# Moving eight per-row multiplies from VectorE to ScalarE, and half of the Q/K weight loads from GpSimd's DMA queue to SyncE's

**Trace summary.** One profiled execution on the slowest core, in us unless ns is written; L12 is line 12 of the kernel. 1 busy time (PEld: TensorE's weight loads), 2 busy tenths in 40 slices (PEclk: granted clock), 3 DMA queues, 4 the chain that ended last, 5 costly groups with the idle time before them and its releaser, 6 DMA issues.

```text
span 3169.7 us, 28891 instructions; the slowest of 8 cores (3149.3 to 3169.7 us)
## 1 busy us (share of the span) xinstructions
PE 1660.1 (52%) x8174; PEld 836.3 (26%) x8174; DVE 1234.2 (39%) x2293; ACT 647.7 (20%) x1196; POOL 240.6 (8%) x400
## 2 busy tenths in 40 slices
PE   0046546564655656555656565555655565653232
PEld 0022222322232323222232223232322222232121
DVE  1012426262615253352626262525335262624433
ACT  0012222212221212222222222221222222220000
POOL 0110000000010100001000101010000100000100
PEclk6576778686777877777868687787777687876555
DMA  7782344545352543434454545253443434433476
GB/s 130 105 205 97 108 167 140 173 139 173 127 176 89 173 140 124 155 110 159 137 173 140 172 133 179 86 181 125 131 162 113 153 126 146 140 120 97 141 243 210
DMA packets 156945, 459.23 MB, mean 145 GB/s; under 512 B 14197, under 2 KB 26486, under 8 KB 146294
## 3 DMA queue, kind: packets, MB, share of 16 engines
q1 hardware_dynamic: 101046, 243.46, 24.4%
q0 software_dynamic: 46528, 146.82, 16.3%
q10 hardware_dynamic: 9216, 67.11, 5.8%
HBM read 432.17 MB, written 58.72 MB: 155 GB/s over the span
## 4 chain that ended last, share of the span: by engine, by line
PE 35%; DVE 20%; DMA 16%; ACT 15%; issue 10%; POOL 2%; DVEq 1%; ACTq 1%; POOLq 0%; SPq 0%
DMA wp<-wproj_bf 6%; PE PA L572 6%; DMA wqkvg_bf<-wqkvg 4%; PE PA L506 4%; PE PB L506 4%; PE PA L759 3%; PE PC L382 3%; PE PB L759 3%; PE PC L572 3%; DMA outT<-out_sb 3%; ACT v_sb L582 2%; PE PD L572 2%; DVE gst L697 2%; DVE gst L694 2%; POOL xp_sb L773 2%
## 5 line engine op out<-in xcount | busy, mean ns | idle before, releaser
L572 PE MATMUL PA<-wnb,lnx_sb 128*128 128x512 bf16 x1024 | 337.6, 414 | 49.5 <-ACT v_sb L582 27.6
L371 DVE TENSOR_TENSOR ao_sb<-qs_sb 128x1024 bf16<-128x1024 bf16 x64 | 44.3, 693 | 778.9 <-ACT qs_sb L368 778.9
L572 PE MATMUL PC<-wnb,lnx_sb 128*128 128x512 bf16 x512 | 213.7, 417 | 237.5 <-ACT v_sb L582 212.0
L759 PE MATMUL PA<-ggT_sb,wp 128*128 128x256 bf16 x1024 | 238.6, 322 | 135.9 <-DMA wp<-wproj_bf 109.6
L506 PE MATMUL PA<-wnb,lnx_sb 128*128 128x512 bf16 x512 | 172.1, 421 | 174.0 <-DMA wnb<-wqkvg_bf 158.9
L759 PE MATMUL PB<-ggT_sb,wp 128*128 128x256 bf16 x1024 | 239.1, 322 | 23.2 <-ACT pe_sc L770 23.2
L572 PE MATMUL PD<-wnb,lnx_sb 128*128 128x512 bf16 x512 | 211.7, 413 | 14.9 <-ACT v_sb L582 6.6
L453 POOL DMA_DIRECT2D wnb<-wqkvg_bf x192 | 104.0, 543 | 1442.3 <-PE PB L506 947.6
L506 PE MATMUL PB<-wnb,lnx_sb 128*128 128x512 bf16 x512 | 167.1, 411 | 3.4 <-ACT qbf L517 3.4
L759 PEld LDWEIGHTS PA<-ggT_sb,wp 128*128 128x128 bf16 x1024 | 106.2, 114 | 202.2 <-issue 176.4
L773 POOL TENSOR_TENSOR xp_sb<-pe_sc,x 128x256 f32<-128x256 f32 x128 | 92.6, 723 | 837.8 <-ACT pe_sc L770 824.1
(11 more groups left out here) (216 smaller groups left out, 2706.7 us busy)
## 6 DMA issues: line engine op xcount, KB each, us to landing
wp<-wproj_bf SPq DMA_DIRECT2D x256, 512.0 KB, 6.0
wnb<-wqkvg_bf SPq DMA_DIRECT2D x192, 512.0 KB, 5.4
wnb<-wqkvg_bf POOLq DMA_DIRECT2D x192, 512.0 KB, 5.7
x<-xt ACTq DMA_DIRECT2D x16, 1024.0 KB, 4.9
tab<-tabs ACTq DMA_DIRECT2D x16, 1024.0 KB, 7.0
xp<-xp_sb ACTq DMA_DIRECT2D x16, 1024.0 KB, 5.9
x<-xp POOLq DMA_DIRECT2D x16, 1024.0 KB, 9.2
outT<-out_sb ACTq DMA_DIRECT2D x16, 1024.0 KB, 5.1
```

The source lines that it names most:

```text
L371: S.op("vector", lambda E, a=a, b=b: E.tensor_tensor(xsq_fl[:, a:b], xbf_fl[:, a:b], xbf_fl[:, a:b], ALU.mult), reads=[xbf_fl[:, a:b]], wr ...
L572: S.op("tensor", lambda E, m=m, k=k, P=P, wb=wb: E.matmul(P, lnx_sb[:, k, m * 128:(m + 1) * 128], wb[:, k % 4, :], start=(k == 0), stop=(k ...
L759: S.op("tensor", lambda E, vtp=vtp, sub=sub, vt=vt, f=f, P=P, fo=fo: E.matmul(P[:, fo:fo + C], wp_sb[vtp % 4][:, sub, f * 128:(f + 1) * 12 ...
```

**Timings so far.**

| | before |
|---|---|
| time, median of 3 runs | 3209.63 us (3164.3 to 3232.59) |
| the profiled execution's own time | 3171.38 us |
| its span, slowest core | 3169.7 us (cores 3149.3 to 3169.7) |
| TensorE matmul busy | 1660.1 us, 52% |
| VectorE busy | 1234.2 us, 39% |
| ScalarE busy | 647.7 us, 20% |
| GpSimd busy | 240.6 us, 8% |
| chain that ended last | PE 35%, DVE 20%, DMA 16%, ACT 15%, issue 10% |

**Computes.**

```python
x = x + retention(layernorm(x), W_qkv, W_g, W_proj, decay)   # 8 heads, d 1024, v 2048
u = layernorm(x)
# expert layer on u
mu = mean(u); var = var(u)
z = (u - mu) * rsqrt(var + EPS) * ln_g + ln_b
z_sent = mean(z, axis=tokens)
z_bn = (z_sent - bn_mean) * rsqrt(bn_var + EPS) * bn_g + bn_b
probs = softmax(z_bn @ Wr + br); idx = argmax(probs); gate = probs[idx]
y = relu(z @ W_down[idx] + b_down[idx]) @ W_up[idx] + b_up[idx]
x = x + y * gate
```

**Modification.** The eight multiplies by `ln_g` in `b1_rest` are done by ScalarE's activation with a scale per partition in place of VectorE's tensor_scalar. `qk_pre`, which loads the Q/K weights of the next chunk, issues all eight loads from SyncE, where four came from GpSimd. The loads of the value and gate weights stay as they are.

```diff
     def qk_pre(c):
         for nb0 in (0, 2):
-            qk_bufs[(c, nb0)] = load_pair_bufs(nb0, q2="gpsimd")
+            qk_bufs[(c, nb0)] = load_pair_bufs(nb0)
...
         for k in range(KF):
-            S.op("vector", lambda E, k=k: E.tensor_scalar(
-                out_sb[:, k, :], out_sb[:, k, :], lng[:, k:k + 1], None, ALU.mult),
+            S.op("scalar", lambda E, k=k: E.activation(
+                out_sb[:, k, :], out_sb[:, k, :], AF.Copy, scale=lng[:, k:k + 1]),
                 reads=[out_sb[:, k, :], lng[:, k:k + 1]], writes=[out_sb[:, k, :]])
```

**Outcome.** Slower: a run takes 3.0% more time than it did.

| | before | after |
|---|---|---|
| time, median of 10 runs each | 3178.13 us (3164.3 to 3232.59) | 3269.14 us (3259.23 to 3282.79) |
| ratio after to before | | 1.0297, 95% interval 1.0272 to 1.0321 |
| span of the profiled execution | 3169.7 us | 3271.1 us |

The change made the kernel slower by 2.97%, which is 94.4 us on 3178.13 us; the medians differ by 91.0 us. The ten runs of before have a lower median than the three that were known ahead of the prediction.

What follows compares the result with a forecast made beforehand. Bound by a serial hand-over among ScalarE, VectorE and TensorE around the second layer norm's scaling, not an engine's total. 3209.6 + 88 (78 in 13 chunks, 7, 3) - 6 gave about 3290 us, leaned to 3285 us; range 3230 to 3325 us.

Steps and rivals of the forecast that it cites:

- The multiplies ended in slack on VectorE, and stand on the path on ScalarE, 4.5 us a turn.: Second layer norm's scaling: eight multiplies between ScalarE's transpose drains and cast, 0.56 us apiece, 4.5 us in each of 13 chunks.
- The reduction now ends later than the first cast and holds up the second, 1.5 us a turn.: VectorE's 2286 ns reduction, queued behind the multiplies, ends about 1.5 us after the first cast, delaying square and second cast.
- Chunk 14 pays 7 us, the last two stretches 3 us.: End of the kernel: chunk 14, with no cast to hide the reduction, adds some 7 us; the last two stretches together 3 us.
- The loads pay only at the start, 6 us.: Q/K weight loads moved to SyncE: issued earlier in chunk 0, still sharing DMA engines with casts, they gain 6 us, not 20.
- The rival: ScalarE's multiplies overlap the wait for TensorE's transposes, the start gains 20 us: about 3205 us; no chance of its own given.

**Why the prediction was right.**

The measured 3269.14 us lie in the forecast range of 3230 to 3325 us, and the forecast loss of over 2% came: the ratio is 1.0297 (1.0272 to 1.0321). The mechanism was right too; how near the time came is in part luck (see below, under the absolute time).

**The main cause.** In these traces ScalarE runs its instructions in the order in which they were recorded. The change put eight multiplies between its last drain of the transposes and its first cast of the next input, a stretch where TensorE waits for ScalarE, and the casts start only when the multiplies are done, 4.70 us later. TensorE's idle time ahead of the layer norm statistics rose from 159.1 to 237.9 us, 78.8 of the 94 us. Three runs show the cause. With only the multiplies moved the ratio was 1.0301 (1.0266 to 1.0337), against 0.9994 (0.9968 to 1.0019) with only the weight loads moved. With the whole change, but the multiplies placed in a slot where ScalarE had sat idle for 7.86 us, the ratio was 1.0020 (0.9985 to 1.0055) and the idle time 159.3 us. What cost was the place, not the engine.

**"The multiplies ended in slack on VectorE, and stand on the path on ScalarE, 4.5 us a turn."** Right, and the size nearly so: 4.70 us from the first start to the last end, and 58.6 us in 13 turns from the group norm to the cast, 4.5 us each. One multiply measured 506 ns, and they started 0.60 us apart; the prediction had taken 0.56 us, from the 381 ns of a plain copy of that shape plus the hand-over. The Trainium skill, "ScalarE: Activation LUTs", section "What ACT_TABLE_LOAD costs", gives 186 ns + 0.833 ns for each column with an immediate scale and bias, and about 93 ns more for each operand that is a pointer to a value per partition. An estimate by that page is 186 + 93 + 213 = 492 ns for 256 columns, and this trace agrees to some 3%, with 498 to 509 ns.

**"The reduction now ends later than the first cast and holds up the second, 1.5 us a turn."** Right: the second cast's wait for the square rose from 0.89 to 2.51 us, and the stretch from the first cast to the projection by 22.7 us in 13 turns, 1.75 us each. With the reduction put behind the squares that wait was 0.89 us again, the stretch lost 21.0 of the 22.7 us, and the kernel took 3246.14 us, a ratio of 1.0216 (1.0159 to 1.0274). That interval just overlaps the full change's, so it is the traces that show this part.

**"Chunk 14 pays 7 us, the last two stretches 3 us."** Measured 7.3 us and 3.9 us, in one trace each.

**"The loads pay only at the start, 6 us."** Right in kind, somewhat too large: some 4 us. The time can't show it: with only the loads moved the ratio was 0.9994 (0.9968 to 1.0019), and 6 us are 0.2%. The traces do. From the landing of the last cast of the Q/K/V/gate weights to the first group norm, the eight cores took 180.8 us (177.9 to 182.4) before and 176.8 us (175.6 to 179.2) after; with only the multiplies moved 179.9 us (178.3 to 181.6), and with only the loads moved 176.3 us (174.8 to 177.9). The reason given was right as well. The load that the prediction calls the last one needed is the first of the four on GpSimd's queue. Moved, it was issued 27 us earlier (144.37 us against 171.61 us) but took 34.56 us in place of 20.78 us to land, so that it landed 13.5 us earlier, or 11 us earlier when both are counted from the last of those casts (35.3 us against 46.5 us); the next of the four gained little over 1 us (46.3 us against 47.6 us). The loads share the DMA engines with the casts of the projection weights. From 140 to 172 us, before the change, GpSimd's queue had 88.0% and SyncE's 13.9% of the DMA engines' time:

```profile
q0 software_dynamic: 862, 3.28, 88.0%
q1 hardware_dynamic: 216, 0.82, 13.9%
```

The Trainium skill, "DMA: Bandwidth & Descriptors", section "Issuing engines are not separate DMA queues", says that DMAs from any issuing engine run on the same 16 DMA engines and interleave, so that issuing from another one saves only the time of the issue. This trace agrees on the sharing, by the longer 34.56 us. But what was saved here is not the half microsecond of an issue: it is the time for which GpSimd's queue held the loads back behind casts, each waiting for an earlier one: before the change it issued its first of these loads at 171.61 us, SyncE at 146.24 us.

**The absolute time.** That the forecast of 3285 us stood only 16 us high is luck, for its errors cancelled. It started from 3209.63 us, the median of three scattered runs, where ten runs give 3178.13 us: 31.5 us too high. Its increase of 82 us was 9.0 us under the 91.0 us between the medians (12 us under the 94.4 us of the ratio), and rounding and leaning down took 6.6 us more. The increase was short by 4 us for the multiplies and the reduction (82 us in the medians of the cores against 78), by 2 us at the start, by 1 us in the last stretches, and by the projections, 5.5 us longer in the medians of the cores, a row that the forecast didn't have. The projections took 424.2 to 443.0 us on the cores of before and 438.8 to 447.3 us on those of after, so how much of that row is the change and how much the scatter of the cores stays open.

**The rival**, that ScalarE's multiplies would overlap a wait for TensorE and cost little, failed for the place the change gave them: that wait lies ahead of the last gate drains, the multiplies were recorded behind them. Given that slot, they did just what the rival said. Its time of 3205 us doesn't follow from its own terms: with the multiplies free and 20 us gained at the start it would be 3209.6 - 20, about 3190 us.

**What to carry to other kernels.**

Before moving an instruction to a less busy engine, look at what stands directly ahead of and behind its new place in that engine's queue, and whether another engine waits there: 4.7 us of work cost 4.5 us a turn in one place and nothing in another a few drains earlier, on an engine that was 20% busy. Look as well at the consumer left on the old engine: the reduction, queued ahead of the squares, passed the delay on and added 1.7 us a turn of its own. Moving loads to another queue helps when their issue is late, and by less than the issue gains while the DMA engines are busy: 27 us of earlier issue gained 11 us for the first landing and some 4 us for the kernel's start. And read such a gain from a fixed event, on all cores: a time that is good to 0.3% of 3170 us can't show 4 us, and one core's start can be off by as much.

**What the runs showed of the hardware.**

A 128x256 f32 multiply with a scale per partition took ScalarE 506 ns (498 to 509) from SBUF, against 353 ns on VectorE. A plain copy of that shape from PSUM took ScalarE 381 ns. Eight in a row, each waiting for the one before, took 4.70 us, so that they started 0.60 us apart ((4.70 - 0.51) / 7).

A 512 KB load issued while casts were under way took 34.56 us to land when issued at 144.37 us, and 20.78 us when issued at 171.61 us, nearer to the end of the casts.

Removing 64 of GpSimd's 400 instructions (207.1 us busy against 240.6 us), all of them DMA issues, left the time where it was to within the interval (ratio 0.9994, 0.9968 to 1.0019).
